# Routing the last experts' tokens during the linear attention, and reading their second weights in place

**Trace summary.** The page is one execution under the profiler, slowest core; times in us unless marked ns, Lnnn a source line. Parts: engine busy times, 40 slices in busy tenths (PEclk is TensorE's granted clock), DMA queues, the critical chain, the costliest instruction groups (busy, mean ns, idle before and its releaser), DMA issues. The chain is left out here.

```text
span 967.1 us, 21800 instructions
## 1 busy us (share of the span) xinstructions
PE 757.7 (78%) x7877; PEld 586.9 (61%) x7877; DVE 614.4 (64%) x1492; ACT 426.7 (44%) x897; POOL 444.6 (46%) x570
## 2 busy tenths in 40 slices
PE   1567899999999999997556777787998872776764
PEld 1144666666677777775446766654676661775663
DVE  3773577777666666674875767775566657555554
ACT  0551555655554444442634545504666642322222
POOL 0435012222256776677046666204655542676761
PEclk9975999999999999998767999957999985789996
DMA  5910000000000000000011112306000010111115
GB/s 156 292 56 0 1 2 1 2 2 1 2 2 2 14 18 13 13 14 28 1 30 43 43 42 43 20 0 197 7 19 18 18 35 6 36 45 34 41 38 175
DMA packets 35966, 36.48 MB, mean 38 GB/s; under 512 B 4515, under 2 KB 28056, under 8 KB 35876
## 3 DMA queue, kind: packets, MB, share of 16 engines
q1 hardware_dynamic: 28644, 23.19, 8.0%
q0 software_dynamic: 5120, 9.98, 4.8%
q10 hardware_dynamic: 2112, 2.10, 0.7%
HBM read 26.86 MB, written 8.91 MB: 37 GB/s over the span
## 5 line engine op out<-in xcount | busy, mean ns | idle before, releaser
L819 DVE TENSOR_REDUCE attend_negmax<-ps 128x4 f32<-128x1024 f32 (+1 forms) x128 | 139.8, 1092 | 96.9 <-PE ps L559 96.4
L742 ACT ACTIVATE attend_prob<-ps 128x1024 f32<-128x1024 f32 (+1 forms) x128 | 110.6, 864 | 161.4 <-PE ps L576 161.2
L559 PE MATMUL ps<-attend_key,attend_query 32*128 32x256 f32 (+2 forms) x1024 | 130.3, 372 | 11.2 <-DVE attend_negmax L819 10.1
L576 PE MATMUL ps<-attend_query,attend_key 32*128 32x256 f32 (+2 forms) x1024 | 127.7, 345 | 0.0
L1667 POOL DMA_INDIRECT sums_xs<-table,sums_source x80 | 82.4, 1030 | 71.9 <-DVE sums_source L1601 33.2
L559 PEld LDWEIGHTS ps<-attend_key,attend_query 32*128 32x128 f32 x1024 | 82.5, 191 | 53.7 <-issue 48.3
L1386 PE MATMUL ps<-sums_xT,sums_own 128*128 128x128 f32 x640 | 89.6, 291 | 31.6 <-ACT sums_hidden L1728 19.2
L1386 PEld LDWEIGHTS ps<-sums_xT,sums_own 128*128 128x128 f32 x640 | 83.5, 204 | 36.9 <-DVE sums_own L1375 24.4
L568 PE MATMUL ps<-attend_maxT,pick 32*128 32x256 f32 (+2 forms) x512 | 100.6, 389 | 0.5 <-ACT attend_prob L742 0.5
L576 PEld LDWEIGHTS ps<-attend_query,attend_key 32*128 32x128 f32 x1024 | 78.2, 186 | 0.3
L1728 ACT ACTIVATE sums_hidden<-ps 128x512 f32<-128x512 f32 x80 | 47.9, 598 | 63.1 <-PE ps L1386 50.5
(11 more groups left out here) (357 smaller groups left out, 1800.9 us busy)
## 6 DMA issues: line engine op xcount, KB each, us to landing
w<-in_L_ffn_w SPq DMA_DIRECT2D x1, 4096.0 KB, 27.9
table<-rows SPq DMA_DIRECT2D x32, 128.0 KB, 1.8
x<-in_x ACTq DMA_DIRECT2D x4, 512.0 KB, 8.1
experts<-in_L_ffn_W SPq DMA_DIRECT2D x1, 2048.0 KB, 8.8
experts<-in_L_ffn_W SPq DMA_DIRECT2D x4, 512.0 KB, 9.8
rows<-outputs SPq DMA_DIRECT2D x8, 256.0 KB, 5.6
out<-expert_result SPq DMA_DIRECT2D x8, 256.0 KB, 2.4
sums_xs<-table,sums_source POOLq DMA_INDIRECT x80
```

Of the source, the lines that this page charges most:

```text
L559: return nc.tensor.matmul(ps[:, SCORE + i, at:at + width], query[rows, n % 3, a * 128:(a + 1) * 128], key[rows, n % 3, odd, from_:from_ + ...
L576: return nc.tensor.matmul(ps[:, KEY_SCORE + i, at:at + width], key[rows, n % 3, odd, b * 128:(b + 1) * 128], query[rows, n % 3, from_:from ...
L742: nc.scalar.activation(of_pair(t // 4, t % 4)[:, :, 0:wide], ps[:, KEY_SCORE:KEY_SCORE + 2, 0:wide], ACT.Exp).then_inc(prob_ready, 1)
L819: last = nc.vector.tensor_reduce(out=negmax[:, s // 4 % 2, :, r:r + 2, odd].rearrange("p a r -> p r a"), in_=ps[:, SCORE:SCORE + 2, 0:2 * ...
```

**Old kernel.**

| what | value |
|---|---|
| median of 3 runs | 970.55 us |
| the profiled execution: its own time, its span | 968.88 us, 967.1 us |
| TensorE busy over the span | 757.7 us (78%) |
| VectorE busy | 614.4 us (64%) |
| ScalarE busy | 426.7 us (44%) |
| GpSimd busy | 444.6 us (46%) |
| granted TensorE clock, mean | 0.902 of full speed |

**Reference program.**

```python
# linear attention, then a residual add and a layer norm over the channels
out = einsum('bhnd,bhnde,bhn->bhne', q, cumsum(k v), 1 / (q . cumsum(k)))
t = t + out @ Wo + bo
xt = layernorm(t)
# last experts: E=8, D=128, F=512
logits = xt @ Ws + bs
routes = argmax(softmax(logits)); prob_max = max(softmax(logits))
y = gelu(xt @ W1[route] + b1[route]) @ W2[route] + b2[route]
t = t + y * prob_max
```

**Change tried.** The expert of each token is chosen, counted and given a place inside the linear attention's stream, four tiles at a time; each expert has its own region of a DRAM buffer `slots`, and GpSimd scatters each tile of rows (128 values and the token's number) there, one tile per slot of the stream. At the end of the stage VectorE lists which expert and which row each of the 40 loop tiles has, and SyncE writes a blank block behind each expert's rows. The ordering stage is gone. In the loop SyncE loads each tile with one plain DMA at an address it reads from SBUF; GpSimd only scatters results, to the numbers that came with the rows. VectorE copies 644 values of each expert instead of 1156, and TensorE reads the expert's number itself and takes the second weights from the resident array. `mix_means` does each group with four matmuls of 32 rows and 256 columns, in four PSUM banks. The table writes of the linear stage are gone.

```diff
+                sp.wait_ge(blank_set, 2)
+                sp.dma_start(slots[BLANK_ROW:BLANK_ROW + 128, :], blank[:]).then_inc(filled, 16)
+                sp.wait_ge(fills_known, 1)
+                for e in range(E3):
+                    at = sp.value_load(fill_row[0:1, e:e + 1], min_val=0, max_val=BLANK_ROW)
+                    sp.dma_start(slots[bass.ds(at, 128), :], blank[:]).then_inc(filled, 16)
+                sp.wait_ge(filled, 16 * (E3 + 1))
+                sp.wait_ge(scattered, 16 * TILES)
...
+                nc.gpsimd.memset(blank[:, 0:C], 0.0).then_inc(blank_set, 1)
+                nc.gpsimd.memset(blank[:, C:C + 1], 1.0).then_inc(blank_set, 1)
+                nc.gpsimd.tensor_copy(before16[:], consts["before"][:])
+                nc.gpsimd.tensor_copy(ones16[:], consts["ones"][:]).then_inc(counts_cast, 1)
                 signals.clear(pool)
+
+                def scatter(t):
+                    pool.wait_ge(position_ready, t // TOGETHER + 1)
+                    if t == 0:
+                        pool.wait_ge(numbered, 1)
+                    pool.wait_ge(rows_ready, t // 2 + 1)
+                    nc.gpsimd.indirect_dma_start(
+                        out=slots[:, :], out_offset=bass.IndirectOffsetOnAxis(ap=position[:, t:t + 1], axis=0),
+                        in_=rows[:, t, :], in_offset=None, bounds_check=BLANK_ROW - 1).then_inc(scattered, 16)
...
+                    if 0 <= s - 17 < TILES:
+                        scatter(s - 17)
...
+                def count(g):
+
+                    pe.wait_ge(chosen_ready, g + 1)
+                    if g == 0:
+                        pe.wait_ge(counts_cast, 1)
+                    pe.wait_ge(vaug_ready, min(2 * g + 9, IMAGES))
+                    pe.wait_ge(tokens_ready, min(2 * g + 6, IMAGES))
+                    own = chosen[:, g % 2]
+                    wide = TOGETHER * E3
+                    nc.tensor.matmul(ps[:, MISC, 0:wide], before16[:], own.rearrange("p t e -> p (t e)"), start=True,
+                                     stop=False, skip_group_check=True)
+                    for k in range(1, TOGETHER):
+                        nc.tensor.matmul(ps[:, MISC, k * E3:wide], ones16[:],
+                                         own[:, 0:TOGETHER - k].rearrange("p t e -> p (t e)"), start=False,
+                                         stop=False, skip_group_check=True)
+                    for k in range(TOGETHER):
+                        mm = nc.tensor.matmul(ps[:, MISC, wide:wide + E3], ones16[:], own[:, k], start=False,
+                                              stop=k == TOGETHER - 1, skip_group_check=True)
+                    mm.then_inc(counted, 1)
...
+                        if s % 4 == 0 and 0 <= s // 4 - 4 < GROUPS:
+                            count(s // 4 - 4)
...
+                def choose(g, rest):
+
+                    tiles = slice(TOGETHER * g, TOGETHER * (g + 1))
+                    index = consts["index"][:, None, 0:E3].to_broadcast(few)
+                    own = logits[:, tiles, :]
+                    if not rest:
+                        dve.wait_ge(logits_taken, 2 * g + 2)
+                        link(nc.vector.tensor_tensor(own, own, gate_bias[:, None, :].to_broadcast(few), ALU.add))
+                        link(nc.vector.tensor_reduce(out=top[:, tiles], in_=own, axis=AX.X, op=ALU.max))
+                        link(nc.vector.tensor_tensor(scratch[:], own, top[:, tiles, None].to_broadcast(few),
+                                                     ALU.is_equal))
+                        return
+                    link(nc.vector.tensor_tensor(scratch[:], scratch[:], index, ALU.mult))
+                    link(nc.vector.tensor_reduce(out=first[:], in_=scratch[:], axis=AX.X, op=ALU.min))
+                    nc.vector.tensor_tensor(chosen[:, g % 2], index, first[:, :, None].to_broadcast(few),
+                                            ALU.is_equal).then_inc(chosen_ready, 1)
+
+                def place_tokens(g):
+                    wide = TOGETHER * E3
+                    dve.wait_ge(counted, g + 1)
+                    nc.vector.tensor_tensor(base[:, g + 1, :], base[:, g, :], ps[:, MISC, wide:wide + E3], ALU.add)
+                    nc.vector.tensor_tensor(risen[:], ps[:, MISC, 0:wide].rearrange("p (t e) -> p t e", e=E3),
+                                            base[:, g, None, :].to_broadcast(few), ALU.add).then_inc(counts_read, 1)
+                    dve.wait_ge(counts_read, g + 1)
+                    link(nc.vector.tensor_tensor(risen[:], risen[:], chosen[:, g % 2], ALU.mult))
+                    link(nc.vector.tensor_reduce(out=place[:], in_=risen[:], axis=AX.X, op=ALU.add))
+                    nc.vector.tensor_copy(position[:, TOGETHER * g:TOGETHER * (g + 1)], place[:])\
+                        .then_inc(position_ready, 1)
+
+                def list_tiles():
+                    total, padded, end, jump = (ends[:, i, :] for i in range(4))
+                    final = base[:, GROUPS, :]
+                    nc.vector.tensor_copy(fill_row[:], final).then_inc(fills_known, 1)
+                    link(nc.vector.tensor_tensor(total, final, base[:, 0, :], ALU.subtract))
+                    link(nc.vector.tensor_scalar(ends_int[:], total, 127.0, None, ALU.add))
+                    link(nc.vector.tensor_single_scalar(ends_int[:], ends_int[:], 7, ALU.arith_shift_right))
+                    link(nc.vector.tensor_copy(padded, ends_int[:]))
+                    link(nc.vector.tensor_tensor_scan(end, consts["ones"][:, 0:E3], padded, 0.0, ALU.mult, ALU.add))
+                    link(nc.vector.tensor_scalar(jump, padded, -128.0, float(REGION), ALU.mult, ALU.add))
+                    shape = [128, S3, E3]
+                    link(nc.vector.tensor_tensor(past[:], end[:, None, :].to_broadcast(shape),
+                                                 consts["tile"][:, 0:S3, None].to_broadcast(shape), ALU.is_le))
+                    link(nc.vector.tensor_tensor(jumps[:], past[:], jump[:, None, :].to_broadcast(shape), ALU.mult))
+                    expert_at, jumped, row_at = (tile_at[:, i, :] for i in range(3))
+                    link(nc.vector.tensor_reduce(out=expert_at, in_=past[:], axis=AX.X, op=ALU.add))
+                    link(nc.vector.tensor_reduce(out=jumped, in_=jumps[:], axis=AX.X, op=ALU.add))
+                    link(nc.vector.scalar_tensor_tensor(out=row_at, in0=consts["tile"][:, 0:S3], scalar=128.0,
+                                                        in1=jumped, op0=ALU.mult, op1=ALU.add))
+                    link(nc.vector.tensor_scalar(tile_expert[:], expert_at, float(E3 - 1), None, ALU.min))
+                    link(nc.vector.tensor_scalar(tile_row[:], row_at, float(BLANK_ROW), None, ALU.min))
+
+                nc.vector.tensor_copy(rows[:, :, C:C + 1].bitcast(UINT32), consts["token"][:, :, None])\
+                    .then_inc(numbered, 1)
+                link(nc.vector.tensor_scalar(base[:, 0, :], consts["tile"][:, 0:E3], float(REGION), None, ALU.mult))
...
+                    g = s // 4 - 4
+                    if s % 4 == 1 and 0 <= g < GROUPS:
+                        place_tokens(g)
+                    if s % 4 in (2, 3) and 0 <= g + 1 < GROUPS:
+                        choose(g + 1, s % 4 == 3)
...
-    nc.vector.tensor_copy(own[:, r % ring, :], weights[:, bass.ds(e, 1), :].rearrange("p a f -> p (a f)"))\
+    nc.vector.tensor_copy(own[:, r % ring, :], weights[:, bass.ds(e, 1), 0:own.shape[2]].rearrange("p a f -> p (a f)"))\
...
-                flat = spread[:].rearrange("p j c -> p (j c)")
                 for g in range(PARTS):
-                    for a in range(2):
-                        i = 2 * g + a
-                        if i >= 4:
-                            pe.wait_ge(added, i - 3)
-                        nc.tensor.matmul(ps[:, 2 + i % 4, :], weightT[:, g, :], flat[:, a * 512:(a + 1) * 512],
-                                         start=True, stop=True).then_inc(mixed, 1)
+                    for r in range(4):
+                        part = slice(32 * r, 32 * r + 32)
+                        if g >= 2:
+                            pe.wait_ge(added, g - 1)
+                        mm = nc.tensor.matmul(ps[:, 4 * (g % 2) + r, 0:2 * C], weightT[part, g, :],
+                                              spread[part].rearrange("p j c -> p (j c)"), start=True, stop=True)
+                    mm.then_inc(mixed, 1)
...
-                for i in range(2 * PARTS):
-                    dve.wait_ge(mixed, i + 1)
-                    at = tokens[:, 4 * i:4 * i + 4, :]
-                    nc.vector.tensor_tensor(at, at, ps[:, 2 + i % 4, :].rearrange("p (t c) -> p t c", c=C),
+                for g in range(PARTS):
+                    dve.wait_ge(mixed, g + 1)
+                    at = tokens[:, 8 * g:8 * g + 8, :].rearrange("p (r j) c -> p r (j c)", j=2)
+                    nc.vector.tensor_tensor(at, at, ps[:, 4 * (g % 2):4 * (g % 2) + 4, 0:2 * C],
```

(112 more changed lines are left out.)

44 lines of the change are left out of this document (28 added, 16 removed).

**Predicted.** The prediction took GpSimd's two indirect DMAs per tile to bound the loop over the last 40 tiles. Loop, ordering, mixing and linear stage summed as 970.5 - 34 - 5 - 5 + 9 = 935.5 us, range 917 to 953.

**Outcome.** New time over old: 0.9573, so faster.

The changed kernel takes 929.24 us (median of 8 runs, 925.7 to 930.99), against 969.73 us for the kernel before in the same comparison: a ratio of 0.9573, 95% interval 0.955 to 0.9597. That is 40.5 us less. The profiled execution took 925.93 us, with a span of 924.2 us against 967.1 us; it is one of the shorter executions, so its difference of 42.9 us is a little above that of the medians.

A forecast was written before the change was run, and what follows sets the result against it.

The forecast's parts named there:

- The loop, forecast as 34 us less: Loop over the 40 last tiles: from about 129 us to some 94 us with one indirect DMA per tile left.
- 2.3 us per tile: Loop after the change: TensorE is the next bound, 16 matmul halves under 2.4 us, about 2.3 us with fewer waits.
- Bound by two indirect DMAs on GpSimd: Loop before: GpSimd's DMAs of 1.17 and 1.07 us, 0.3 us issue behind each, make 2.8 us; 3.2 us with stalls.
- The ordering, forecast as 5 us less: Ordering between 799.98 and 817.91 us, all on the path, gives way to a cheaper chain: a gain of 5 us.
- 13 us were to replace 18: Ordering's replacement: last four tiles' choice, count, place, four scatters, landing, blank blocks and first load take 13 us for 18.
- The linear stage, forecast as 9 us more: Linear stream: a scatter per slot brings GpSimd close to full ahead of the masks, counting adds VectorE work: 9 us more.
- The danger that the forecast named: Linear stream: all 32 scatters on top of the slots, 47 us instead of 9, kernel 973 us; slower had chance 0.04.
- The mixing, forecast as 5 us less: Mixing the means: loses most of 7.80 us of matmuls and some VectorE preparation, VectorE's adds remain: 5 us less.
- The sum of 935.5 us: Whole kernel: 970.5 - 34 - 5 - 5 + 9 = 935.5 us, predicted as 935 us.

**Why the prediction was right.**

The main cause of the measured 40 us is that the gather left GpSimd's queue. With it gone the loop over the 40 last tiles takes 82.5 us instead of 127.7. With everything else of the change kept and an indirect gather of the same size put back in GpSimd's order for each tile, and waited for, the loop took 131.1 us and the kernel 980.8 us; when nothing waited for that gather, 133.2 us and 984.3 us (on a chip where the kernel before took 975.4). The gather put back was an addition to the plain load; whether any third DMA per tile would do the same was not tried. The part of the change that shortens VectorE's copy and lets TensorE read the second weights in place has no share that shows: undone in the changed kernel it gave 926.9 us against 929.2 us, and done alone in the kernel before 972.5 us against 969.3 us.

- **The loop, forecast as 34 us less, was 45 us less.** The direction was right, and so was the engine that would bound the loop next. The size of the term was off at TensorE. The forecast took 2.3 us per tile from 16 matmul records of a mean 0.29 us. These add up to 4.6 us and were counted as halves because they overlap, but how much they overlap depends on the stretch. The mean hardly moved with the change (0.28 us), while TensorE's busy time per matmul fell from 132 ns (79.93 us for 605, at a granted clock of 0.93) to 112 ns (71.71 us for 643, at 1.00): with 17 matmuls a tile that is 2.25 and 1.90 us. The price stood in the trace of before, in the last tiles of its loop, where TensorE had no waits:

```profile
939.12 0.90 PE ps L1386 x8
940.02 0.89 PE ps L1947 x8
940.91 0.89 PE ps L1386 x8
```

- **"Bound by two indirect DMAs on GpSimd" was right about the culprit and short on the mechanism.** The forecast counted 2.8 us of issue a tile, 113 of the 127.7 us, and left the rest to stalls. A fill of the same length on GpSimd in the gather's place cost 17.7 us in the loop (100.2 us against 82.5), and part of that came from VectorE's copies, which rose from 0.50 to 1.60 us. The gather cost 49 us when the transposes waited for it and 51 us when they did not. So 31 to 33 us belong to the second indirect DMA beyond the time that it holds GpSimd, the lower granted clock that came with it included (0.85 and 0.86 over the loop, 0.96 beside the fill). In the trace they are pauses of 2 to 5 us after each third tile, in which VectorE and ScalarE wait for work of TensorE that is recorded as over, and the profile mostly names no releaser. What makes these pauses stays open; only that they come with the added indirect DMA is shown. In the kernel before the pauses look different, since the transposes wait for the gathers there, so it isn't shown that they are the same 31 to 33 us.
- **The ordering, forecast as 5 us less, was 2.4 us more.** This is the step that failed: 13 us were to replace 18. From the first operation of the last choice to the first transpose of the loop it took 20.5 us before (799.98 to 820.48) and 20.6 us after (802.47 to 823.09), and the choice began 17.2 us behind the last mask instead of 14.9. Choice, count and place took only 2.7 us. Then SyncE wrote the eight blank blocks one behind another in 11.6 us, from 807.14 to about 818.7 us, and their landing closed the stage. The forecast named these blocks and gave them no time of their own. GpSimd had a backlog too: 18 of the 32 scatters came behind the last mask, seven of them, 1.28 us or more apart, from 805.24 us on, when the last places were known. But their last issue ended at 814.1 us, before the blocks. Written from two queues the blocks took 10.6 us in all, and this stretch was 2.0 us shorter.
- **The linear stage, forecast as 9 us more, was 4.4 us more.** The forecast put a scatter into each slot. Of the 32, 34 us in all, only 14 with 15.4 us fell among the masks, and there GpSimd's wait for the probabilities fell from 40.9 to 27.2 us. The danger that the forecast named, all 32 on top of their slots for 47 us, did not come. TensorE was busy for 87% of this stage instead of 90%, and it waited for masks for 3 us in the stretch from 730 to 770 us.
- **The mixing, forecast as 5 us less, was 4.8 us less** from its last transpose to the next stage (12.66 to 7.89 us). TensorE's 9 us of matmuls over all rows became two runs of 2.09 and 2.37 us over groups of 32 rows, and VectorE's four additions of about 1.2 us now set the pace.

The sum of 935.5 us came within 7 us of 929.2 because the loop's extra 11 us and the linear stage's 5 stand against 7 us on the way into the loop. That they partly cancel is luck: the sum was right to a per cent with three terms that were not.

**What to carry to other kernels.**

Where a loop has a gather and a scatter on GpSimd's queue, take one away by arranging the data earlier, and weigh the move by what is behind it: here the next engine was TensorE at full clock, so the loop fell to TensorE's own 1.90 us a tile. Price a stage that becomes bound by TensorE from a stretch where it runs without waits (here the last tiles of the old loop had shown 0.89 us a product), not with the mean of the loop that it waited in. Count what a stage's removal leaves at its end (here a row of DMAs at addresses that are read one by one, and a backlog of scatters), since that is a chain of its own.

**What the runs showed of the hardware.**

- An indirect gather added to an indirect scatter and a plain load per tile came with pauses of 2 to 5 us about each third tile, which the scatter and the load with a fill of equal length on GpSimd did not have: 133.2 against 100.2 us for 40 tiles.
- A fill of 1.24 us on GpSimd lengthened an fp32 copy of 644 values on VectorE from 0.50 to 1.60 us.
- Eight DMAs of 64.5 KB to DRAM at addresses read from SBUF were issued over 11.6 to 13.5 us from SyncE's queue alone, beside GpSimd's scatters, and over 10.6 us with four on SyncE's queue and four on ScalarE's.
- An address loaded by TensorE itself for each tile left no trace in its pace: 82.5 us with it, 82.15 us without.
